# A GRU step's scan output is placed in PSUM, in the bank of another small tile

## The diff under test

The scan's output n_pre moves from two SBUF tiles to PSUM. The bank that held turned_r alone is now one tile, turned: its first 128 columns are turned_r of the two parts, the next 16 are n_pre of the two parts, 8 each. The scan writes there and tanh reads from there. Instructions, their order and their waits stay the same.

```diff
-    r_pairs, n_pre = ([sb(f"{g}_{p}", [P, B, PC, 2]) for p in range(PARTS)] for g in ("r_pairs", "n_pre"))
+    r_pairs = [sb(f"r_pairs_{p}", [P, B, PC, 2]) for p in range(PARTS)]
...
-    all_turned_r = ps("turned_r", (P, PARTS, DK, PC))
-    turned_r = [all_turned_r[:, p, :, :] for p in range(PARTS)]
+    turned = ps("turned")
+    turned_r = [turned[:, PC * DK * p:PC * DK * (p + 1)].rearrange("p (o c) -> p o c", c=PC) for p in range(PARTS)]
+    n_pre = [turned[:, PARTS * PC * DK + B * PC * 2 * p:PARTS * PC * DK + B * PC * 2 * (p + 1)]
+             for p in range(PARTS)]
...
                 act.activation(h_triples[p][:, :, :, 0:3:2].rearrange("p b c i -> p (b c) i"),
-                               n_pre[p][:, :, :, 1:2].rearrange("p b c i -> p (b c) i").to_broadcast([P, B * PC, 2]),
+                               n_pre[p].rearrange("p (m i) -> p m i", i=2)[:, :, 1:2].to_broadcast([P, B * PC, 2]),
                                ACT.Tanh).then_inc(triples_made[p], 1)
...
-            dve.tensor_tensor_scan(flat(n_pre[p]), flat(r_pairs[p]), flat(n_pairs[p][:, t, :, :, :]), 0.0,
+            dve.tensor_tensor_scan(n_pre[p], flat(r_pairs[p]), flat(n_pairs[p][:, t, :, :, :]), 0.0,
                                    ALU.mult, ALU.add).then_inc(npre_made[p], 1)
```

## The computation

```python
def cell(h, x):
    gi = x @ W_ih + b_ih
    gh = h @ W_hh + b_hh
    i_r, i_z, i_n = jnp.split(gi, 3, axis=-1)
    h_r, h_z, h_n = jnp.split(gh, 3, axis=-1)
    r = jax.nn.sigmoid(i_r + h_r)
    z = jax.nn.sigmoid(i_z + h_z)
    n = jnp.tanh(i_n + r * h_n)
    h_new = (1.0 - z) * n + z * h
    return (h_new, h_new)
...
x = x + _L0_cond_ref(x, cond_2048, L0_cond_Wq, L0_cond_Wo)     # [16, 256, 512]
x = x + _L1_cond_ref(cond_2048, x, L1_cond_W_ih, L1_cond_W_hh, L1_cond_b_ih, L1_cond_b_hh)
```

## The kernel as it stood

| | |
|---|---|
| time, median of 3 runs | 944.27 us (942.83 to 944.46) |
| the profiled execution | 944.44 us |
| its span, slowest core | 942.7 us (cores: 937.9 to 942.7) |
| PE busy | 881.0 us (93%) |
| DVE busy | 494.7 us (52%) |
| ACT busy | 445.0 us (47%) |
| POOL busy | 194.1 us (21%) |
| chain that ended last | PE 60%, DVE 15%, ACT 8%, issue 2% |

### Its profile

The page is one execution under the profiler, slowest core; times in us unless marked ns, Lnnn a source line. Parts: engine busy times, 40 slices in busy tenths (PEclk is TensorE's granted clock), DMA queues, the critical chain, the costliest instruction groups (busy, mean ns, idle before and its releaser), DMA issues.

```text
span 942.7 us, 42710 instructions; the slowest of 8 cores (937.9 to 942.7 us)
## 1 busy us (share of the span) xinstructions
PE 881.0 (93%) x18598; PEld 488.1 (52%) x18598; DVE 494.7 (52%) x2669; ACT 445.0 (47%) x1945; POOL 194.1 (21%) x611
## 2 busy tenths in 40 slices
PE   6698989999999999999999999999999999999997
PEld 2222365555555555555555555555555555555443
DVE  3657455555555545555555555555555555555554
ACT  1244534444444545444545445444444444444443
POOL 3576831111111111111111111111111211111111
PEclk8799999999999999999999999999999999999999
DMA  7784200000000000000000000000000000000000
GB/s 126 125 189 148 102 8 3 8 3 9 3 10 3 9 3 19 3 9 4 9 3 6 5 3 20 4 9 3 9 3 9 3 4 20 3 9 3 9 2 13
DMA packets 15919, 22.01 MB, mean 23 GB/s; under 512 B 1866, under 2 KB 12786, under 8 KB 15732
## 3 DMA queue, kind: packets, MB, share of 16 engines
q1 hardware_dynamic: 15732, 19.29, 9.0%
HBM read 9.78 MB, written 1.05 MB: 11 GB/s over the span
## 4 chain that ended last, share of the span: by engine, by line
PE 60%; DVE 15%; ACT 8%; issue 2%; DVEq 0%
PE sums L913 57%; DVE turned_r L852 6%; ACT z_triples L820 4%; DVE states L865 4%; ACT h_triples L823 4%; DVE n_pairs L852 4%; PE gi_sum L894 3%; DVE turned_z L852 2%; PE y_turned L906 0%; PE gi_sum L889 0%; ACT L808 0%; ACT y_rows L802 0%; ACT n_pairs L786 0%; ACT sums L797 0%; DVE y L715 0%
## 5 line engine op out<-in xcount | busy, mean ns | idle before, releaser
L913 PE MATMUL sums<-whh,states 128*2 128x192 f32 x16384 | 725.3, 326 | 32.8 <-DVE states L865 28.6
L913 PEld LDWEIGHTS sums<-whh,states 128*2 128x2 f32 x16384 | 381.1, 85 | 322.8 <-DVE states L865 140.1
L818 ACT ACTIVATE r_pairs<-turned_r 128x4 f32<-128x4 f32 x512 | 89.7, 175 | 371.2 <-DVE turned_r L852 371.2
L852 DVE STREAM_TRANSPOSE turned_r<-sums 128x64 f32<-128x64 f32 x512 | 130.8, 255 | 245.6 <-PE sums L913 245.6
L763 POOL COPY h_triples<-states 128x4 f32<-128x4 f32 x512 | 102.0, 199 | 684.6 <-DVE states L865 684.6
L865 DVE TENSOR_TENSOR_SCAN states<-z_triples,h_triples 128x12 f32<-128x12 f32 x512 | 93.5, 183 | 141.1 <-ACT h_triples L823 141.1
L852 DVE STREAM_TRANSPOSE n_pairs<-sums 128x64 f32<-128x64 f32 x512 | 133.8, 261 | 0.0
L820 ACT ACTIVATE z_triples<-turned_z 128x4 f32<-128x4 f32 x512 | 106.2, 207 | 37.3
L823 ACT ACTIVATE h_triples<-n_pre 128x8 f32<-128x8 f32 x512 | 107.2, 209 | 0.0
L852 DVE STREAM_TRANSPOSE turned_z<-sums 128x64 f32<-128x64 f32 x512 | 106.0, 207 | 0.0
L861 DVE TENSOR_TENSOR_SCAN n_pre<-r_pairs,n_pairs 128x8 f32<-128x8 f32 x512 | 89.5, 175 | 0.0
(11 more groups left out here) (81 smaller groups left out, 259.8 us busy)
## 6 DMA issues: line engine op xcount, KB each, us to landing
wih<-in_wih SPq DMA_DIRECT2D x4, 768.0 KB
whh<-in_whh SPq DMA_DIRECT2D x4, 768.0 KB
keys<-q_hi SPq DMA_DIRECT2D x12, 128.0 KB, 3.9
qrys<-q_hi SPq DMA_DIRECT2D x12, 128.0 KB, 3.9
x_proj<-in_x SPq DMA_DIRECT2D x4, 256.0 KB, 3.0
keys<-q_mid SPq DMA_DIRECT2D x8, 128.0 KB, 4.5
qrys<-q_mid SPq DMA_DIRECT2D x8, 128.0 KB, 4.8
x_res<-in_x SPq DMA_DIRECT2D x2, 512.0 KB, 6.6
```

What stands on the lines that cost most here:

```text
L818: act.activation(r_pairs[p][:, :, :, 1], turned_r[p][:, 0:B, :], ACT.Sigmoid).then_inc(pairs_made[p], 1)
L852: return dve.transpose(out, sums[t % 2][:, p, gate * PC * DK:gate * PC * DK + PC * DK])
L913: mm = pe.matmul(sums[t % 2][DK * j:DK * j + B, p, 0:SUMS], states[:, t, k // PC, :, k % PC, 2], whh[:, k, j, p, :], start=False, stop=(k ...
```

## Measured

The edit saved 1.0% of the run time.

The changed kernel takes 933.47 us (median of 5 runs), the kernel before, in the same series, 944.46 us. The ratio is 0.9895, with a 95% interval of 0.9883 to 0.9907: faster by 1.05%, some 9.9 us. (The medians are over all runs, the ratio leaves disturbed ones out.) The profiled execution took 933.47 us, with a span of 931.7 us on its slowest core and 927.4 to 931.7 us over the eight. The mean granted clock of TensorE, as a share of full speed, was 0.984 to 0.990 over the cores in both profiles, so the clock is no part of the difference.

The account below looks back on a forecast made before the run. The prediction took a four-engine loop, run 256 times, as the bound, with only part 0's chain counting. Scan plus 48 ns, tanh minus 32, up to 10 vanishing: 1.5 to 4.1 us more, so 946.8 us, range 938.5 to 950.0.

Parts of the forecast that it names:

- The tanh loses about 32 ns: Tanh reading n_pre from PSUM: should get 32 ns shorter, as sigmoids take 175 ns from PSUM and 207 ns from SBUF.
- The scan gains about 48 ns: Scan writing n_pre to PSUM: should take 48 ns longer, as transposes take 255 ns into PSUM, 207 ns into SBUF.
- the prediction's own sum: Part 0's chain: the scan's 48 ns growth and the tanh's 32 ns loss, net 16 ns more a step.
- the prediction's sign: Whole kernel: a little slower, 946.8 us; chance of slower by over 0.2% 0.47.
- Up to 10 ns may vanish, because the tanh is also held by the sigmoid of z ahead of it: ScalarE's queue: a later scan end costs less than its whole growth, so 6 to 16 ns a step.
- Only part 0's chain counts: Loop of each time step: part 1's chain runs beside TensorE's other work, so only part 0's adds time.
- Sharing the bank costs nothing: PSUM bank of turned_r and n_pre: no cost seen, as the sigmoid of r is waited for before the scan writes.
- The way to the other side: Rival for scan and tanh: scan hardly grows, tanh's 32 ns come off every step, 936.1 us; faster by over 0.2%: 0.33.

## Afterwards

### Why the prediction was wrong: the scan's price was a sixth of the estimate, and part 1 counts too

**The main cause of the gain.** The tanh reads its input from PSUM instead of SBUF and takes 178 ns instead of 209 ns; the scan that writes the input takes 183 ns instead of 175 ns. So the chain of each of the two parts is 23 ns a step shorter, and both chains are in the loop: the step fell from 3,132.4 to 3,094.8 ns on average, and the kernel by 1.05% (ratio 0.9895, 0.9883 to 0.9907). With the move made for part 0 alone the kernel took 938.35 us, for part 1 alone 938.79 us, against 944.44 us before; either half saves 18 ns of the step.

**The tanh loses about 32 ns: right.** The prediction compared the sigmoid that reads PSUM (175 ns) with the one that reads SBUF (207 ns). The tanh lost 31 ns. When the sigmoid of r was made to read SBUF, it took 208 ns: the same price a third time. The Trainium skill, in Perfetto Trace Analysis, section Optimizing Scalar/DVE Operations, puts ScalarE's access overhead at about 93 ns for SBUF and 51 ns for PSUM. The traces agree on the direction; the difference here is 31 to 33 ns of recorded duration, not 42.

**The scan gains about 48 ns: wrong, and this turned the sign.** The price was taken from two transposes of the same shape, 255 ns into PSUM and 207 ns into SBUF. They differ in a second thing, their place: one is the first of three behind a wait or another kind of operation, the other the third in a row. The page before has a third duration that fits no fixed price: the second of the three transposes writes SBUF too, in another stride, and took 261 ns:

```profile
L852 DVE STREAM_TRANSPOSE n_pairs<-sums 128x64 f32<-128x64 f32 x512 | 133.8, 261 | 0.0
```

With the first one's output moved to SBUF it still took 241 ns. So 14 ns of the 48 go with PSUM, and 33 ns stay when the memory is the same. Measured by itself, the scan pays 8 ns for an output in PSUM whether it has 8, 64 or 256 elements, and a transpose 15 to 17 ns. With 8 ns in place of 48, the prediction's own sum is 8 - 32 = -24 ns a step, the measured sign, and each part's chain lost 23 ns. The same section of the Trainium skill gives about 60 ns of access overhead for VectorE on SBUF and 125 ns on PSUM. Taken for the scan's output, with 42 ns off for the tanh, that makes an estimate of 23 ns more a step and would have kept the prediction's sign; the 8 ns measured here for an output in PSUM decide against it.

**Up to 10 ns may vanish, because the tanh is also held by the sigmoid of z ahead of it: wrong, nothing vanished.** The tanh started 34 ns after the scan's end before the change and 34 ns after it since (averages over the steps). It followed the scan in both, and started 7 to 8 ns later behind the sigmoid's start, 176 ns instead of 169 ns. All 8 ns of the scan were paid. The chain of waits runs through the sigmoid of z, whose record had not ended when the tanh began; that made it look like the holder, and it was none.

**Only part 0's chain counts: wrong, and this is the other part of the missed size.** The chain of waits shows part 0's chain alone, because the piece that it gives to TensorE, 1.92 us, holds a wait that the view does not print. TensorE needs part 1's state in the middle of that piece: in a step near 502 us its weight loads stood still for 0.28 us until that state came. VectorE begins part 1 only when part 0's last scan is issued, so part 1's state came 1,037 ns after part 0's. With only part 1's n_pre moved that lag fell to 1,014 ns, and the stretch from part 0's state to the next sums of part 0 from 1,993.6 to 1,975.0 ns, with part 0's chain untouched. Part 0 moved alone saved 18.4 ns a step and part 1 moved alone 18.2 ns, so half of the gain is part 1's.

**Sharing the bank costs nothing: borne out.** The transpose, the sigmoid of r and the handovers between them kept their times to 1 ns, and with the transpose's output moved out of the bank again the scan took the same 183 ns.

**Why the step lost 38 ns and not the 46 ns of both chains.** In 191 of the 235 steps from the 20th on, over which these averages are taken, it did lose 46.2 ns. In the other 44, TensorE also multiplies a share of the input projection that is 128 columns wide, and its own work, 2.71 us for the sums and 0.42 us for that share, is as long as the step was before: 3,132.7 ns before the change, 3,132.1 ns after it. Until the change both kinds of steps took the same 3,132 ns, so the averages of the kernel before do not tell them apart.

**The way to the other side was the right story with terms missing.** The prediction's rival said that the short scan grows hardly at all and the tanh's 32 ns come off every step, at 936.1 us. That it came within 3 us of the measured 933.47 us is in part luck: it left out the scan's 8 ns, part 1's 23 ns and the 44 steps that gain nothing. With them the step loses 37.6 ns, and 944.3 us less 37.6 ns x 256 = 9.6 us is 934.7 us.

What stays open: the 33 ns between the first and the third transpose are only in part explained by what stands ahead of them (251 ns behind a wait and 232 ns behind a scan, for the first one with its output in SBUF). No run put the third one first, and it reads other columns of the sums.

### What to carry to other kernels

Take the price of an output or an input in another memory from operations that differ in nothing else, the place in their engine's queue included; two transposes of one shape that stand first and third in a row were no such pair here. In a chain of tiny operations, a tile that VectorE writes and ScalarE reads was better in PSUM for the scan as for the transpose: 8 to 17 ns paid by the writer, 31 to 33 ns gained by the reader. And where a chain of waits gives one long piece to an engine, look in the code for waits in the middle of that piece: what ends them is in the loop too, and its time counts although the view does not name it. Before pricing such a gain by the number of steps, look for steps in which one engine's own work is as long as the loop: here 44 of 235 gained nothing.

### What was not expected of the hardware

- The price of PSUM as VectorE's output was fixed and small in these runs: 8 ns for a scan at any of three lengths (8, 64 and 256 elements), 15 to 17 ns for a transpose of 64 elements, with or without a step of 2 in the output.
- A transpose's recorded time depends on what is ahead of it. Into SBUF, the first of a part's three took 251 ns behind a wait, as one did alone, and 232 ns right behind a scan; the third took 207 ns.
- The copy behind the second part's tanh in ScalarE's queue, which seeds the sums two steps on, went from 476 to 489 ns. With only part 0 moved, whose tanh is not the one just ahead of it, it stayed at 476 ns; with only part 1 moved it was 489 ns. So the tanh's record lost 31 ns and that of the copy behind it gained 13 ns; the copy still ended 28 ns sooner after the tanh's start (564 ns instead of 592 ns). Here the copy is off the path.
